# Reordering the GpSimd, SyncE and side programs of a transformer layer, and storing a group's sums in one transfer

### What does this kernel compute?

```python
x = L0_attn_x                                  # 8 x 512 x 128
xn = _layernorm(x, axis=-1)
# attention, H = 16, hd = 8
q, k, v = split_heads(xn @ Wq), split_heads(xn @ Wk), split_heads(xn @ Wv)
v_r = einsum('bhnd,sd->bhns', v, rope)
scores = softmax(einsum('bhnd,bhmd->bhnm', q, k) / sqrt(hd), axis=-1)
out = einsum('bhnm,bhms->bhns', scores, v_r)
out = einsum('bhnt,ts->bhns', out, rope)
attn = out.transpose(0, 2, 1, 3).reshape(B, T, D) @ Wo + bo
# feed-forward, one weight set per batch
h1 = einsum('gmh,goh->gmo', xg, W1) + b1[:, None, :]
h2 = einsum('gmo,gho->gmh', h1, W2) + b2[:, None, :]
x = x + attn + h2
```

### What was edited?

Some side jobs move to other visits (the table is indexed by batch modulo 3). GpSimd's program takes the q split ahead of the first maxima of a batch, the b1 product ahead of the second (from batch 1 on), the normalisation ahead of the third, and the bias addition behind the fourth. SyncE's program loads the first stack ahead of the second maxima, stores the group's sums after it, and stores y earlier. The sums of a group, 4 heads of 9 used rows each, are stored as one transfer of all 128 rows of `u_sb`, into a scratch of 32 rows for each head, in place of four transfers of 9 rows.

```diff
--- before.py
+++ after.py
@@ -85,13 +85,13 @@
 
 
 SIDE_OF = [
-    {1: ("q", 1), 5: ("k", 1), 9: ("v", 1), 13: ("w12", 1), 17: ("xnT", 2), 11: ("out0", -1), 15: ("out1", -1)},
+    {1: ("q", 1), 3: ("k", 1), 5: ("v", 1), 13: ("w12", 1), 17: ("xnT", 2), 9: ("out0", -1), 11: ("out1", -1)},
     {1: ("q", 1), 3: ("k", 1), 7: ("v", 1), 15: ("w12", 1), 19: ("xnT", 2), 11: ("out0", -1), 13: ("out1", -1)},
-    {2: ("q", 1), 6: ("k", 1), 10: ("v", 1), 14: ("w12", 1), 18: ("xnT", 2), 11: ("out0", -1), 13: ("out1", -1)},
+    {0: ("q", 1), 2: ("k", 1), 6: ("v", 1), 14: ("w12", 1), 18: ("xnT", 2), 10: ("out0", -1), 12: ("out1", -1)},
 ]
 SIDE_AT = {first_visit(b) + v: (name, b + of) for b in range(B) for v, (name, of) in SIDE_OF[b % 3].items()
            if 0 <= b + of < B}
-SIDE_AT |= {0: ("xnT", 1), 3: ("k", 1), 5: ("w12", 0)}
+SIDE_AT |= {0: ("xnT", 1), 5: ("w12", 0), 9: ("v", 1)}
 JOBS = [SIDE_AT[v] for v in sorted(SIDE_AT)]
 
 
@@ -164,7 +164,7 @@
 
         q_dram = nc.dram_tensor("q_scratch", [H, HD, NP, NP, T], F32).ap()
         k_dram = nc.dram_tensor("k_scratch", [H, HD, NP, NP, T], F32).ap()
-        u_dram = nc.dram_tensor("u_scratch", [H, HD + 1, T], F32).ap()
+        u_dram = nc.dram_tensor("u_scratch", [H, 32, T], F32).ap()
         edge_dram = nc.dram_tensor("edge_scratch", [NP, NPAIR, T], F32).ap()
         r_dram = nc.dram_tensor("r_scratch", [H, T], F32).ap()
 
@@ -478,7 +478,7 @@
             def evac_u(group):
                 act.wait_ge(pv_done, 4 * group + 4)
                 if group >= NG:
-                    act.wait_ge(u_out[group % NG], 64 * (group // NG))
+                    act.wait_ge(u_out[group % NG], 16 * (group // NG))
                 copy(u_sb[:, group % NG, :], ps_u[:, :]).then_inc(u_done, 1)
 
             def exp_tile(n):
@@ -533,7 +533,7 @@
                 visit(v)
 
             act.wait_ge(pv_done, TILES // GH)
-            act.wait_ge(u_out[NG - 1], 64 * (B - 1))
+            act.wait_ge(u_out[NG - 1], 16 * (B - 1))
             for n in range(2):
                 columns = slice(n * T // 2, (n + 1) * T // 2)
                 copy(u_sb[:, NG - 1, columns], ps_u[:, columns]).then_inc(u_done, 1)
@@ -755,28 +755,30 @@
             inverse_std(1)
             normalise(1)
             for b in range(B):
+                if b < B - 1:
+                    split_qk(b + 1, 0)
                 split_max(4 * b + 1)
                 if b < B - 1:
-                    split_qk(b + 1, 0)
                     split_qk(b + 1, 1)
-                split_max(4 * b + 2)
                 if b == 0:
                     pool.wait_ge(side_evac, job("w12", 0) + 1)
                     add_bias(0)
-                if b < B - 1:
-                    pool.wait_ge(side_mm, job("w12", b) + 1)
+                if 0 < b < B - 1:
                     multiply_b1(b + 1)
+                split_max(4 * b + 2)
                 if b > 0:
                     norm(b - 1)
-                split_max(4 * b + 3)
+                if b == 0:
+                    pool.wait_ge(side_mm, job("w12", 0) + 1)
+                    multiply_b1(1)
                 if b + 2 < B:
                     inverse_std(b + 2)
                     normalise(b + 2)
+                split_max(4 * b + 3)
                 if b < B - 1:
+                    split_max(4 * b + 4)
                     pool.wait_ge(side_evac, job("w12", b + 1) + 1)
                     add_bias(b + 1)
-                if b < B - 1:
-                    split_max(4 * b + 4)
 
         @block.sync
         def _(sp):
@@ -825,12 +827,12 @@
                 if b > 0 and g == 0:
                     sp.wait_ge(heads_in, 16 * b)
                     sp.wait_ge(den_in, 16 * b)
-                for j in range(GH):
-                    sp.dma_start(u_dram[GH * g + j, :, :], u_sb[32 * j:32 * j + HD + 1, g, :]).then_inc(u_out[g], 16)
+                sp.dma_start(u_dram[GH * g:GH * g + GH, :, :].rearrange("j r t -> (j r) t"), u_sb[:, g, :]
+                             ).then_inc(u_out[g], 16)
 
             def load_heads(b):
                 for g in range(NG):
-                    sp.wait_ge(u_out[g], 64 * b + 64)
+                    sp.wait_ge(u_out[g], 16 * b + 16)
                 if b > 0:
                     sp.wait_ge(norm_done, b)
                 sp.dma_start(den[:, :], u_dram[:, HD, :].rearrange("h (k t) -> h k t", k=HD)).then_inc(den_in, 16)
@@ -850,14 +852,15 @@
                 sp.dma_start(out[b, :, :].rearrange("(c p) d -> p c d", p=P), y[:, :, :]).then_inc(y_out, 16)
 
             def batch(b):
+
                 last = b == B - 1
                 if b > 0:
                     tiles_done(4 * b - 1)
                     load_stack(3)
-                    if not last:
-                        sp.wait_ge(side_mm, job("w12", b) + 1)
-                        load_ffn(b + 1)
                     store_u(b - 1, 3)
+                if 0 < b < B - 1:
+                    sp.wait_ge(side_mm, job("w12", b) + 1)
+                    load_ffn(b + 1)
                 store_max(4 * b + 1)
                 if b > 0:
                     load_heads(b - 1)
@@ -866,19 +869,19 @@
                         sp.wait_ge(stack_in[g], 64 * b + (64 if g else 0))
                     sp.wait_ge(qk_split, 4 * b + 2)
                     store_q(0)
+                    sp.wait_ge(qk_split, 4 * b + 4)
+                    store_k(0)
                 if b > 0:
                     store_rden(b - 1)
                 if not last:
-                    sp.wait_ge(qk_split, 4 * b + 4)
-                    store_k(0)
+                    tiles_done(4 * b)
+                    stored(b + 1)
+                    load_stack(0)
                     store_u(b, 0)
                 if b > 0:
                     load_rden(b - 1)
                 store_max(4 * b + 2)
                 if not last:
-                    tiles_done(4 * b)
-                    stored(b + 1)
-                    load_stack(0)
                     if b == 0:
                         sp.wait_ge(side_mm, job("w12", 0) + 1)
                         load_ffn(1)
@@ -886,13 +889,12 @@
                     load_stack(1)
                     store_u(b, 1)
                 store_max(4 * b + 3)
+                if b > 0:
+                    store_y(b - 1)
                 if not last:
                     tiles_done(4 * b + 2)
                     load_stack(2)
                     store_u(b, 2)
-                if b > 0:
-                    store_y(b - 1)
-                if not last:
                     store_max(4 * b + 4)
 
             x_rows = x.rearrange("b (c p) d -> p (b c) d", p=P)
```

### What does the profiler show before the change?

How to read it: one execution, slowest core, us unless ns; L and a number is a source line. 1 busy time by engine, 2 the same in 40 slices (tenths; PEclk the granted TensorE clock), 3 DMA queues, 4 the chain that set the end, 5 groups by cost and what they waited for, 6 DMA issues and landing times.

```text
span 424.9 us, 7280 instructions
## 1 busy us (share of the span) xinstructions
PE 399.9 (94%) x2534; PEld 185.9 (44%) x2534; DVE 343.9 (81%) x623; ACT 318.9 (75%) x627; POOL 124.3 (29%) x189
## 2 busy tenths in 40 slices
PE   8889989999999899999999999998899989999996
PEld 5454435434453344434443355333454434443433
DVE  2998986979898877999788998898579978899612
ACT  7307876888788766988777887887579877788883
POOL 5172325043411425025420435025140351000100
PEclk9999998999999989999999999999899999999999
DMA  6563551237223461346323461334413451221000
GB/s 167 176 203 117 190 157 53 64 100 254 70 83 109 154 208 25 96 142 216 96 81 109 154 216 51 102 112 172 129 51 109 162 184 58 84 56 59 3 27 25
DMA packets 40712, 49.13 MB, mean 116 GB/s; under 512 B 6650, under 2 KB 23323, under 8 KB 40672
## 3 DMA queue, kind: packets, MB, share of 16 engines
q1 hardware_dynamic: 40676, 48.67, 37.2%
HBM read 27.48 MB, written 20.68 MB: 113 GB/s over the span
## 4 chain that ended last, share of the span: by engine, by line
PE 76%; DMA 9%; ACT 6%; SPq 3%; POOL 2%; DVE 2%; issue 1%; DVEq 0%; POOLq 0%
PE ps_u L310 27%; PE ps_e L286 23%; PE ps_m L275 11%; DMA q_stack<-max_rows 5%; ACT probs L486 4%; PE ps_side L238 3%; PE ps_side L245 2%; PE ps_side L252 2%; PE ps_e L294 2%; PE ps_side L256 1%; SPq L819 1%; DMA k_scratch<-parts 1%; PE ps_side L241 1%; DMA w2T<-in_w2t 1%; DMA k_stack<-k_scratch 1%
## 5 line engine op out<-in xcount | busy, mean ns | idle before, releaser
L560 DVE TENSOR_REDUCE negmax<-ps_m 128x1 f32<-128x512 f32 x512 | 320.1, 683 | 52.2 <-PE ps_m L275 49.4
L486 ACT ACTIVATE probs<-ps_e 128x512 f32<-128x512 f32 x512 | 268.9, 602 | 56.3 <-PE ps_e L286 56.0
L275 PE MATMUL ps_m<-k_stack,q_stack 62*128 62x512 f32 x512 | 184.8, 454 | 2.6 <-DVE k_stack L567 1.3
L286 PE MATMUL ps_e<-q_stack,k_stack 64*128 64x512 f32 x512 | 171.9, 437 | 8.9 <-DMA q_stack<-max_rows 7.9
L310 PE MATMUL ps_u<-probs,v_ones 128*32 128x512 f32 x1024 | 137.2, 608 | 0.2 <-ACT u_sb L449 0.2
L286 PEld LDWEIGHTS ps_e<-q_stack,k_stack 64*128 64x128 f32 x512 | 83.5, 187 | 120.6 <-ACT probs L486 84.3
L275 PEld LDWEIGHTS ps_m<-k_stack,q_stack 62*128 62x128 f32 x512 | 83.1, 186 | 18.1 <-DVE negmax L560 9.1
L688 POOL TENSOR_TENSOR max_parts<-negmax,ones 128x16 fp32r<-128x16 f32 x32 | 7.1, 221 | 165.5 <-DVE negmax L560 165.3
L310 PEld LDWEIGHTS ps_u<-probs,v_ones 128*32 128x32 f32 x1024 | 20.2, 108 | 38.5 <-issue 35.0
L678 POOL TENSOR_TENSOR parts<-qk_f,ones 128x512 fp32r<-128x512 f32 x14 | 14.6, 1040 | 37.6 <-ACT qk_f L449 37.6
L724 POOL TENSOR_SCALAR xn<-x_all,mv,rstd 128x128 f32<-128x128 f32 x28 | 21.9, 794 | 0.7
(11 more groups left out here) (79 smaller groups left out, 218.5 us busy)
## 6 DMA issues: line engine op xcount, KB each, us to landing
q_stack<-q_scratch SPq DMA_DIRECT2D x62, 128.0 KB, 2.5
k_stack<-k_scratch SPq DMA_DIRECT2D x62, 128.0 KB, 2.7
q_scratch<-parts SPq DMA_DIRECT2D x14, 512.0 KB, 3.8
k_scratch<-parts SPq DMA_DIRECT2D x14, 512.0 KB, 3.5
w_sb<-in_w SPq DMA_DIRECT2D x8, 256.0 KB, 3.3
w2T<-in_w2t SPq DMA_DIRECT2D x8, 256.0 KB, 3.6
u_scratch<-u_sb SPq DMA_DIRECT2D x112, 18.0 KB
heads<-u_scratch SPq DMA_DIRECT2D x7, 256.0 KB, 3.4
```

The source lines that it names most:

```text
L275: nc.tensor.matmul(ps_m[:, m % ROUND, :], rows(q_stack, group, i, M_ROWS)[:, c * P:(c + 1) * P], rows(k_stack, group, i, M_ROWS), start=Tr ...
L286: nc.tensor.matmul(ps_e[:, slot % ROUND, :], rows(k_stack, group, i, E_ROWS)[:, c * P:(c + 1) * P], rows(q_stack, group, i, E_ROWS), start ...
L486: nc.scalar.activation(probs[:, n // GH % 3, n % GH, :], ps_e[:, E_SLOTS[n] % ROUND, :], ACT.Exp, scale=float(HD) ** -0.5).then_inc(e_done, 1)
L560: nc.vector.tensor_reduce(negmax[:, group % 2, column:column + 1], ps_m[:, m % ROUND, :], AX_X, ALU.max, negate=True).then_inc(m_done, 1)
```

### How fast was the old version?

| | |
|---|---|
| time of the profiled execution | 426.76 us |
| its span | 424.9 us |
| median of 3 runs (lowest to highest) | 428.01 us (425.16 to 428.45) |
| PE (TensorE matmul) busy | 399.9 us, 94% |
| DVE (VectorE) busy | 343.9 us, 81% |
| ACT (ScalarE) busy | 318.9 us, 75% |
| POOL (GpSimd) busy | 124.3 us, 29% |
| DMA queue q1 | 48.67 MB, 37.2% of 16 engines' span |
| mean granted TensorE clock | 0.988 of full speed |
| PE idle before L286, for the maxima's DMA | 7.9 us |
| PE idle before L294, for the maxima's split (POOL L691) | 5.9 us in 3 waits |

### What was predicted before the run?

TensorE, busy 94% of the span, was taken to set the pace, fed by in-order GpSimd where the change acts. The sum was 428.0 - 14 (gains) + 16.5 (losses) = 430.5 us, with a range of 420 to 438.

### Did it help?

The edit cost 7.9% of the run time.

The changed kernel takes 462.15 us, the median of 4 runs (457.59 to 465.01), against 427.32 us (425.16 to 428.45) in its comparison: a ratio of 1.0786, with a 95% interval of 1.0688 to 1.0885. It is slower by 7.9%. The ratio leaves out one of the 4 runs, that of 465.01 us, which lay over 1.5% above the fastest. The profiled execution took 461.31 us, with a span of 459.5 us against 424.9 and a mean granted TensorE clock of 0.944 against 0.988.

What follows compares the result with a forecast made beforehand.

Steps and rivals of the forecast that it cites:

- The q split ahead of the first maxima split: GpSimd, batches 0, 1, 3, 4 and 6: first maxima transposition comes 1.9 us later behind the q split, 9.5 us lost.
- Batch 0's normalisation ahead of the third maxima split: GpSimd, batch 0: TensorE already stood 2.65 us; normalisation (3.12 us) ahead of that split costs about 3 us more.
- The stored k ahead of the reciprocals' load: SyncE, batches 3 and 6: out0 comes earlier while the reciprocals' load waits for stored k; 2 us each, 4 lost.
- The gains: GpSimd, batches 2 and 5: k moved forward ends the late k split, giving back nearly 5 us each, 10 us.
- The single store: SyncE: one store in place of four saves 2 us each in batches 3 and 6, 4 in all; larger transfer off path.
- The way to the other side: New 1.9 us stalls partly absorbed, freed queue shortens waits for the maxima's DMA: about 420 us; chance of over 1% faster 0.27.

### Why was the prediction right or wrong?

The prediction was 430.5 us, with a range of 420 to 438; the kernel took 462.15 us. Slower was called the likeliest of three, and the size was missed by far.

**The main cause.** GpSimd and SyncE run their programs in order, and each was given a late input ahead of work that TensorE was about to wait for: GpSimd the split of q (and in batch 0 the normalisation of x) ahead of a split of row maxima, SyncE the wait for the stored k ahead of the reciprocals' load and the second transfer of maxima. With GpSimd's order put back alone the kernel took 441.95 us, 20.2 less; with SyncE's alone 444.41 us, 17.7 less; with both 420.44 us, 41.7 less and 1.5% faster than the kernel before. So the two orders are the whole loss, and they add up nearly.

**The q split ahead of the first maxima split: right.** The prediction priced it at 1.9 us in five batches, 9.5 us. The trace has seven such waits of 0.86 to 1.89 us, 10.9 us in all; the two of 0.86 are in batches 2 and 5, which the prediction left out. With this pair alone put back the kernel took 448.38 us, 13.8 less (9.6 by the ratios to the kernel before, which was measured anew beside it). In the profiled executions TensorE's busy time is 4.8 us lower there (409.4 against 414.2), so the waits had drawn some slow clock behind them.

**Batch 0's normalisation ahead of the third maxima split: right, and about right in size.** About 3 us more were forecast. TensorE's wait grew from 2.65 to 4.36 us, and the 8 us behind it ran at a clock of 0.50 and 0.69; from the second to the fourth transposition of maxima in that batch it took 28.2 us (57.94 to 86.13) against 25.0 (51.90 to 76.86), 3.2 us more. Against the 22.9 us of the kernel with both orders put back it is 5.3 us. What GpSimd's other moves cost beyond the q split comes to 20.2 - 13.8 = 6.4 us, or 8.4 by the ratios.

**The stored k ahead of the reciprocals' load: the term that failed.** The prediction saw it ("the reciprocals' load now waits for the stored k: 2 us each, an estimate, 4 in all") for batches 3 and 6 and, together with the earlier output job, for the norm (the heads times the reciprocals of their sums) alone. But the whole block (wait for k to land, then four loads) stands ahead of the second maxima's transfer as well, in every batch with a successor, and for that the sum has nothing. SyncE stood 22.9 us for the stored k, against 4.2 before. TensorE waited 10.3 us for the normalised heads, 5.79 of them in batch 3 and 3.54 in batch 6, where 2 each were forecast, and 9.9 us for the maxima's transfer. With this block alone moved back the kernel took 437.47 us: 24.7 us less (21.1 by the ratios), in place of the 4 forecast. The two waits fell by 7.2 and 7.8 us, to 3.1 and 2.1. In the profiled executions the span fell by 25.3 us: 11.8 of waits and 13.5 of TensorE's busy time, 2.7 of the latter in the start.

**The clock: a term that was missing.** Stalls were priced by their length. The granted clock fell from 0.988 to 0.944 in the mean, and the same matmuls kept TensorE busy for 414.2 us in place of 399.9: 14.3 of the 34.6 us by which the span grew. Of these, 3.2 us lie in the start, where the two programs are alike: the first transposition of maxima came at 31.50 us, against 28.83, which puts 2.7 us on the span. That part is not the change's: in the kernel with GpSimd's order alone put back, which has the same start, it came at 28.85, and in the faster kernel with nothing but the single store at 31.09. The other 11.1 us, about a third of the growth, are a consequence of the stalls: with both orders back the busy time is 398.4 us, though the start was late there too (31.14). The Trainium skill, "TensorE: Matmul & The Clock Gate", section "What's actually happening", says that a monitor sets the clock to full or half by how busy TensorE has been recently. The trace agrees: after 4 us in which TensorE did nothing (68 to 72 us) its clock was 0.50 for the next 4 us, and by 80 us it was back at 1.00.

**The gains: right in size, and covered up.** For k moved forward in batches 2 and 5 the prediction credited 10 us. With both orders back, batch 2 takes 46.1 us from its first transposition of maxima to the next batch's, where it took 50.2, and batch 5 takes 45.3 where it took 51.8: 10.6 us. The single store has a share in that: with it alone the two take 49.6 and 50.2 us, so that 8.4 us are the moved jobs'. In the changed kernel SyncE's block takes the gain back: batch 2 takes 51.4 us. Against the gain stands the norm, now too late for the first half of the output, which is made earlier: TensorE waited 4.3 us for it with both orders back. And batches 1, 3, 4 and 6 take 4.7 us more together there than with the single store alone. The side jobs' net gain is thus small: 420.44 us with them and the single store, 422.87 us with the store alone, and the intervals of the two ratios (0.9778 to 0.9926, 0.986 to 0.9956) overlap, so that it isn't shown to be a gain.

**The single store: right in sum, not in place.** It was called off the path but for the queue time that it frees, with 4 us credited for batches 3 and 6. Alone it gives 4.5 us, at 422.87 against 427.37 us. But in the profiled executions batches 3 and 6 are only 1.4 us shorter; batches 0 and 5 give 3.7, so that the sum came right in part by luck. One issue takes 0.34 us of SyncE's time where the four mostly took 1.35, and the 256 KB land in 2.1 us. The Trainium skill, "Perfetto Trace Analysis", section "DMA Optimizations", advises to batch many small transfers into larger ones. It names throughput as the gain. Here the trace shows another, in SyncE's issue time, while the one transfer moves 3.6 times the bytes.

**The way to the other side**, about 420 us by stalls absorbed in part and by shorter waits for the maxima's transfer, did not come. In batch 1 the time from one transposition of maxima to the next grew from 13.0 us (76.86 to 89.84) to 14.9 us (86.13 to 101.06), which is the whole wait of 1.89 us, and the waits for the transfer grew from 7.9 to 9.9 us.

### What carries over to other kernels?

In a program that runs in order, put last among neighbours the step whose input comes last, and take that from the trace for every kind of iteration: in batch 1 the maxima were ready 2.4 us before q. A wait for a store to land must be priced against every later item of that queue, not against the next one alone; here the second item behind it, the maxima's transfer, cost TensorE as much waiting as the first, the reciprocals' load (7.8 and 7.2 us went when the wait and its loads were moved behind both). And a stall of the busiest engine costs more than its length where its clock falls afterwards.

### What was not expected of the hardware?

- The clock behind a wait did not follow from that wait's length alone. After waits of 1.8 us in the same place of the program, the first maxima of batch 3, the next stretch ran at 1.00 in two kernels (the changed one, and the one with only the stack's load moved back) and at 0.50 in a third (SyncE's whole order back). In the profiled executions of the last two kernels TensorE's busy time differs by 10.1 us (400.7 and 410.8) with nearly equal waits, and over their four runs each the mean granted clock was 0.973 to 0.980 against 0.952 to 0.969. Why one kernel gets the slow clock more often than the other is left open.
- Some executions lose 2 to 3 us in the start with an unchanged program: from 18 to 30 us the mean granted clock was 1.00 in the kernel before and 0.72, between the two levels, in the changed kernel and in the one with both orders back. Its cause is open.
